# Moving the turned marks of the first edge pass from VectorE to ScalarE, and two additions within VectorE's step

## The edit

In this pass alone, ScalarE makes the turned marks, by two operations on all 1024 places (the absolute distance, and then one less that distance, cut at zero), at the head of its step and for the batch two ahead. VectorE's comparison goes. In VectorE's step the reduction of the node parts stands where it can follow the fourth addition, the fifth addition of a batch stands before the subtraction, the sixth ahead of the next weighing, and the seventh and eighth move up. The other kinds of pass keep their order.

```diff
@@ buffers
+        by_act = gat and beside is None
+        near = m.sb("near", [P, (4 if dot else 8) * P], F16) if dot or by_act else None
@@ ScalarE
+                def turn_whole(t, b):
+                    if lives(t):
+                        q = t // 2
+                        act.wait_ge(s_place[q % 2], q // 2 * 16 + 16)
+                        wait(act, s_turned, t)
+                        act.activation(near[:, :], place_row[q % 2][:, t % 2 * 8 * P:t % 2 * 8 * P + 8 * P], ACT.Abs, scale=-1.0, bias=c.lane_p[:, :]).then_inc(s_near, 1)
+                        act.wait_ge(s_near, t + 1)
+                        wait(act, s_at_node, t - 1)
+                        act.activation(turned[b][:, :], near[:, :], ACT.Relu, scale=-1.0, bias=1.0).then_inc(s_turned, 1)
...
                     else:
+                        if by_act:
+                            turn_whole(t + 2, b)
                         if guarded:
                             fading(t, b)
                         weights(t, b)
...
+                if by_act:
+                    turn_whole(0, 0)
+                    turn_whole(1, 1)
                 distances(0)
@@ VectorE, its step in this pass
+                    if gat:
+                        if t == 0:
                             sum_parts(t, b)
+                        add(t - 2, 5, -11, j)
                         weigh(t - 1, n, rp, 0)
-                        add(t - 2, 4, -12, j)
                         meet(t, b, ring)
-                        add(t - 2, 5, -11, j)
+                        add(t - 2, 6, -10, j)
                         weigh(t - 1, n, rp, 1)
                         leak(t, b)
-                        add(t - 2, 6, -10, j)
-                        if gat:
-                            join(t, b)
                         add(t - 2, 7, -9, j)
-                    weigh(t - 1, n, rp, 2)
-                    if guarded:
+                        join(t, b)
+                        weigh(t - 1, n, rp, 2)
                         scan_forward(t, b)
...
                         add(t - 1, 2, -6, j)
                         drop(t, b)
-                        turn(t + 2, b)
                         add(t - 1, 3, -5, j)
+                        sum_parts(t + 1, n)
                         widen(t, b)
                         top(t, b)
-                        if gat:
-                            sum_parts(t + 1, n)
+                        add(t - 1, 4, -4, j)
                         subtract(t, b)
+                        return
```

More of the change, by code:

```diff
@@ L1174, in attention_pass @@
         distance = m.sb("distance", [P, 8, P], F16)
-        near = m.sb("near", [P, 4 * P], F16) if dot else None
+        by_act = gat and beside is None
+        near = m.sb("near", [P, (4 if dot else 8) * P], F16) if dot or by_act else None
         argument = [m.sb(f"argument{b}", [P, NARG, H, 8]) for b in range(2)]
@@ L1569, in _ @@
             def _(dve):
-                windows = (Fours if dot else Windows)(nc, order, mybir.EngineType.DVE, -12, U)
+                windows = (Fours if dot else Windows)(nc, order, mybir.EngineType.DVE, -11 if by_act else -12, U)
                 def turn(t, b):
@@ L1809, in step @@
                         return
-                    else:
-                        if t == 0 or not gat:
+                    if gat:
+                        if t == 0:
                             sum_parts(t, b)
+                        add(t - 2, 5, -11, j)
                         weigh(t - 1, n, rp, 0)
-                        add(t - 2, 4, -12, j)
                         meet(t, b, ring)
-                        add(t - 2, 5, -11, j)
+                        add(t - 2, 6, -10, j)
                         weigh(t - 1, n, rp, 1)
                         leak(t, b)
-                        add(t - 2, 6, -10, j)
-                        if gat:
-                            join(t, b)
                         add(t - 2, 7, -9, j)
-                    weigh(t - 1, n, rp, 2)
-                    if guarded:
+                        join(t, b)
+                        weigh(t - 1, n, rp, 2)
                         scan_forward(t, b)
@@ L1834, in step @@
                         drop(t, b)
-                        turn(t + 2, b)
                         add(t - 1, 3, -5, j)
+                        sum_parts(t + 1, n)
                         widen(t, b)
                         top(t, b)
-                        if gat:
-                            sum_parts(t + 1, n)
+                        add(t - 1, 4, -4, j)
                         subtract(t, b)
+                        return
                     else:
+                        sum_parts(t, b)
+                        weigh(t - 1, n, rp, 0)
+                        add(t - 2, 4, -12, j)
+                        meet(t, b, ring)
+                        add(t - 2, 5, -11, j)
+                        weigh(t - 1, n, rp, 1)
+                        leak(t, b)
+                        add(t - 2, 6, -10, j)
+                        add(t - 2, 7, -9, j)
+                        weigh(t - 1, n, rp, 2)
                         add(t - 1, 0, -8, j)
@@ L1855, in _ @@
                         dve.memset(joined[b][:, :, :], 0.0).then_inc(s_ready, 1)
-                if not dot:
+                if not dot and not by_act:
                     turn(0, 0)
```

## The computation

```python
def _gat_layer(x, src, dst, W, a_src, a_dst, b, num_nodes):   # H = 4 heads, C = 64
    H, C = a_src.shape
    h = (x @ W).reshape(num_nodes, H, C)
    al_s = jnp.einsum('nhc,hc->nh', h, a_src)
    al_d = jnp.einsum('nhc,hc->nh', h, a_dst)
    logits = jax.nn.leaky_relu(al_s[src] + al_d[dst], 0.2)
    alpha = _segment_softmax(logits, dst, num_nodes)
    msg = h[src] * alpha[:, :, None]
    out = jax.ops.segment_sum(msg, dst, num_segments=num_nodes)
    return out.reshape(num_nodes, H * C) + b
```

## Baseline

| | |
|---|---|
| time, median of 3 | 8614.72 us (8607.03 to 8627.43) |
| the profiled execution | 8613.59 us, span 8611.9 us |
| first edge pass: first gather issued | 1087.33 us |
| last gather issued | 2140.50 us |
| busy from 1110 to 2160 us (1050 us) | VectorE 916.84, TensorE 826.62, GpSimd 776.58, ScalarE 411.15 us |
| granted TensorE clock in its ten parts | 0.72 to 0.83 |
| ScalarE waits there for the columns | 520.5 us, 103 times |
| ScalarE, one pass over 128x1024 | 1.06 us |

### One profiled run, no edit

One profiled execution on the slowest core, in us unless ns is written; L12 is line 12 of the kernel. 1 busy time (PEld: TensorE's weight loads), 2 busy tenths in 40 slices (PEclk: granted clock), 3 DMA queues, 4 the chain that ended last, 5 costly groups with the idle time before them and its releaser, 6 DMA issues. The chain is left out here.

```text
span 8611.9 us, 140883 instructions
## 1 busy us (share of the span) xinstructions
PE 5941.2 (69%) x34499; PEld 4143.3 (48%) x34499; DVE 5774.1 (67%) x17044; ACT 4577.6 (53%) x14176; POOL 5951.2 (69%) x6036
## 2 busy tenths in 40 slices
PE   7777777777688888677776788888754444455555
PEld 5444545454555555444443455555553333444444
DVE  8998688888799898666666799999942222211114
ACT  7898533333377777433332477777753333333332
POOL 7898477777477776377773377776657777577774
PEclk9999867877588788777778899898975555555556
DMA  1333244444244433344443466666522222111111
GB/s 50 113 116 104 91 134 138 136 135 126 67 108 103 123 108 87 110 133 131 133 133 101 146 188 185 184 188 184 162 72 53 53 53 53 41 27 27 27 27 44
DMA packets 481994, 902.95 MB, mean 105 GB/s; under 512 B 145314, under 2 KB 254780, under 8 KB 480828
## 3 DMA queue, kind: packets, MB, share of 16 engines
q0 software_dynamic: 226304, 550.69, 24.0%
q1 hardware_dynamic: 254908, 343.24, 12.6%
HBM read 820.41 MB, written 73.07 MB: 104 GB/s over the span
## 5 line engine op out<-in xcount | busy, mean ns | idle before, releaser
L1310 POOL DMA_INDIRECT all_Y<-table,all_row x3328 | 3276.4, 984 | 1326.1 <-issue 899.8
L1944 POOL DMA_INDIRECT all_Y<-table,all_row x1664 | 1570.1, 944 | 551.5 <-issue 506.5
L1960 PE MATMUL g1e_ps_u<-all_Y,g1e_onehot 128*128 128x128 f32 x1664 | 428.7, 439 | 618.0 <-DMA all_Y<-table,all_row 449.7
L1365 PE MATMUL be_ps_u<-all_Y,be_onehot 128*128 128x258 f32 x1664 | 649.6, 540 | 255.9 <-DVE all_acc L1611 249.2
L1994 DVE TENSOR_TENSOR all_acc<-all_acc,g1e_ps_u 128x128 f32 x832 | 238.9, 287 | 821.5 <-PE g1e_ps_u L1960 715.4
L1994 DVE TENSOR_TENSOR all_acc<-all_acc,g2e_ps_u 128x64 f32 x832 | 183.6, 221 | 847.4 <-PE g2e_ps_u L1960 740.6
L1960 PE MATMUL g2e_ps_u<-all_Y,g2e_onehot 128*128 128x64 f32 x1664 | 384.9, 408 | 508.3 <-DMA all_Y<-table,all_row 477.3
L1960 PEld LDWEIGHTS g1e_ps_u<-all_Y,g1e_onehot 128*128 128x128 f32 x1664 | 370.4, 328 | 676.2 <-issue 349.5
L1365 PE MATMUL a1e_ps_u<-all_Y,a1e_onehot 128*128 128x264 f32 x1664 | 687.2, 540 | 8.9 <-DVE all_acc L1611 7.9
L1960 PEld LDWEIGHTS g2e_ps_u<-all_Y,g2e_onehot 128*128 128x128 f32 x1664 | 350.2, 311 | 578.1 <-DMA all_Y<-table,all_row 347.1
L1365 PE MATMUL te_ps_u<-all_Y,te_onehot 128*128 128x264 f32 x1664 | 563.9, 448 | 89.3 <-DVE all_Y L1586 66.8
(11 more groups left out here) (573 smaller groups left out, 16289.0 us busy)
## 6 DMA issues: line engine op xcount, KB each, us to landing
all_Y<-table,all_row POOLq DMA_INDIRECT x4992, 2.5
a1e_place_row<-places_dst SPq DMA_DIRECT2D x52, 512.0 KB
a2e_place_row<-places_dst SPq DMA_DIRECT2D x52, 512.0 KB
be_place_row<-places_src SPq DMA_DIRECT2D x52, 512.0 KB
te_place_row<-places_src SPq DMA_DIRECT2D x104, 256.0 KB, 4.5
all_Y<-lows_dst SPq DMA_DIRECT2D x98, 256.0 KB
all_Y<-codes_dst SPq DMA_DIRECT2D x98, 256.0 KB
all_acc<-lows_src SPq DMA_DIRECT2D x49, 512.0 KB
```

Source lines behind the costliest of these rows:

```text
L1310: pool.indirect_dma_start(out=rows[:, r, k, :], out_offset=None, in_=table, in_offset=bass.IndirectOffsetOnAxis(ap=order.row[:, t * 8 + k: ...
L1365: pe.matmul(ps_u[k % 4][:, 0:R], onehot[b][:, k, :], rows[:, t % RING, k, WEIGHT0:value_c0 + HC] if dot else summand[:, b, k, :], start=Tr ...
L1944: pool.indirect_dma_start(out=rows[:, r, k, :], out_offset=None, in_=table, in_offset=bass.IndirectOffsetOnAxis(ap=order.row[:, t * 8 + k: ...
L1960: last = pe.matmul(ps_u[u][:, k * width:(k + 1) * width], onehot[b][:, k, :], rows[:, r, k, :], start=True, stop=True)
```

## Forecast, written ahead of the run

GpSimd's gathers, 10.03 us a batch, were taken to bound the first edge pass: of some 70 us off VectorE's chain only 26 us arrive, with nothing behind the pass overlapping them, giving 8589 us, range 8571 to 8606.

## Timing with the edit

Run time went up by 1.1%.

| | before | after |
|---|---|---|
| time, median | 8617.56 us (8607.03 to 8627.43, 4 runs) | 8709.26 us (8691.24 to 8725.49, 4 runs) |
| ratio | | 1.0106, 95% interval 1.0094 to 1.0118 |
| profiled execution, span | 8611.9 us | 8689.5 us |
| first edge pass, first to last sum of TensorE | 2178.7 - 1116.2 = 1062.5 us | 2284.9 - 1118.3 = 1166.6 us |
| "te", a later edge pass whose code the change leaves alone, the same way | 6235.8 - 4892.1 = 1343.7 us | 6313.3 - 4997.5 = 1315.8 us |

A forecast was written before the change was run, and what follows sets the result against it.

The forecast's parts named there:

- The register load every fourth step stays as it is: VectorE, first edge pass: with the register loads, the step of about 8.9 us becomes about 9.5 us.
- The two moved additions leave the chain, 0.68 us, and the step falls to about 8.9 us: VectorE's chain, first edge pass: two additions of 0.34 us each move into waits; step falls from 9.61 to about 8.9 us.
- Taking the comparison off VectorE gives nothing: VectorE before the wait for TensorE's columns: the 0.47 us comparison leaves, the reduction takes its place; nothing counted.
- ScalarE has room for two passes a batch: ScalarE, first edge pass: two operations of about 1.06 us a batch fit into its 520 us of waiting for columns.
- The gathers at 10.03 us a batch cap the gain at 26 us: GpSimd, first edge pass: gathers end at about 2131; last rows met at 2134 instead of 2160.3, 26 us gained.
- The strongest way to the other side: First edge pass: column wait or TensorE holds the step at 10.2 us, sums delayed 0.2 us a batch; about 8635 us.

The follow-up runs named there:

- ScalarE's part alone: Kernel before, with ScalarE making the turned marks and VectorE's comparison gone; VectorE's order and load from -12 stay: 8601.26 us, ratio 0.9981.

## Review

### Why the prediction was wrong

The main cause of the slowdown is one register load. Every fourth step VectorE loads 32 window numbers, which say where in SBUF the sums are added, into registers. The reordered step no longer needs number -12, so the change also made this load begin with number -11, at byte 20 instead of byte 16 of a 128-byte stretch of the row. It took 7.15 us instead of 2.10: 27 x 5.04 = 136 us on VectorE, for which GpSimd then waited 136.2 us instead of 35.9 and TensorE 126.2 us. With the same 32 numbers started at byte 16 and all else of the change kept, the loads took 2.10 us again and the kernel 8583.61 us instead of 8709.26. With the start moved to byte 20 in the kernel before and nothing else, the loads took 7.14 us and the kernel 8749.8 us beside 8616.4. A load that starts at byte 24 takes 7.15 us too, so what was fast are the starts at bytes 16, 32 and 96, all multiples of 16 as counted from the start of the row, and what was slow those at 20 and 24.

The Trainium skill, "Runtime: NRT & Kernel Launch", section "Instruction fetch mechanics", puts a register load at about 200 ns per register, even in bulk, and budgets with it the registers that the runtime loads. The slow loads of this kernel come near that figure (7146 / 32 = 223 ns each), the fast ones don't: 2102 / 32 = 66 ns. For these the measurement decides.

Step by step, as the prediction had it:

- **The register load every fourth step stays as it is: wrong, and this is the step that failed.** The prediction priced it by the rows of before (the 10.21 us of a batch beside the 9.61 us of a plain step) and took that for the new load as well. The change of one constant, -12 to -11, wasn't counted as moving anything. It cost 5.04 us a load.
- **The two moved additions leave the chain, 0.68 us, and the step falls to about 8.9 us: right for the shortest steps only.** From subtraction to subtraction the shortest plain step went from 9.61 to 8.91 us with the change as made and to 8.90 with the load put right. But the 78 plain steps of the pass averaged 9.79 us before, 9.51 after the change and 9.53 with the load put right, so 0.27 to 0.29 us of the 0.68 arrived. With the load put right VectorE waits 40.7 us in 86 places for the turned logits, which TensorE makes (1.7 us before, 2 places), and batches come every 10.05 us ((2144.8 - 1109.2) / 103), not 9.5. From 1110 to 2160 us TensorE was busy for 863.93 us there at a granted clock of 0.74, against 826.62 us at 0.77 before; what of the missing gain is the clock wasn't tried.
- **Taking the comparison off VectorE gives nothing: right.** With ScalarE's part alone a batch took 10.21 us, as before, and the wait for the columns grew from 22.5 to 40.2 us.
- **ScalarE has room for two passes a batch: right.** It still waits 379.0 us for the columns in the pass after the change, and 275.3 us with the load put right (520.5 us before); with ScalarE's part alone the pass is as long as before (1062.2 us against 1062.5).
- **The gathers at 10.03 us a batch cap the gain at 26 us: the cap stands, the 26 us were too many.** With the load put right, the gathers began at 1091.42 us and the last was issued at 2134.69, 10.04 us a batch ((2134.69 - 1091.42) / 831 x 8), and GpSimd never stood longer than its 0.3 us between two gathers. But VectorE, at 10.05 us a batch, did not close up to them: it waited for rows once, 0.6 us, and met the last ones 8.9 us behind the end of the gathers (2144.8 - 2135.9) and not 3. The gathers themselves began 4.1 us later in that trace and ended at 2135.9 us instead of 2131. So the last meeting came 15.5 us earlier than before (2144.8 against 2160.3), and the pass became 17.2 us shorter.
- **The strongest way to the other side** was said to be TensorE holding the step, 8635 us. TensorE does hold part of it, but that takes from the gain and makes nothing slower; the way that came true wasn't among those named.

The arithmetic of the pass closes so: the order of VectorE's step gives 17.2 us (1062.5 to 1045.3), and the slow loads cost 121.3 us of their 136 (1045.3 to 1166.6). On average the step with a load went from 11.77 to 16.50 us, which is 4.73 of the 5.04 us of each load, and the plain steps stayed as they were (9.53 and 9.51 us).

One thing stays open. With the load put right the kernel is 32.8 us faster than before, of which the pass explains 17.2 in the traces; the kernel with ScalarE's part alone is 15.1 us faster with no gain in the pass. So it is in part luck that the kernel with the load put right came near the predicted 8589 us. In both, the later pass "te", whose code the change leaves alone, was shorter than the 1343.7 us of before: 1330.3 and 1324.8 us, and 1315.8 us in the change as made. The kernel before with nothing but its load moved to byte 20 shows it too, with 1328.3 us, so it doesn't take ScalarE's passes or the new order. The granted TensorE clock over "te" was 0.91 before and 0.94 after:

```profile
4880.00:6236.00 1356.00, 1117.37 (x4771) 765.26 (x4769) 1258.88 (x2802) 1049.34 (x3199) 942.80 (x922) 0.91 0.63 183
```

```profile
4985.00:6313.00 1328.00, 1083.97 (x4769) 735.67 (x4769) 1247.85 (x2800) 1048.76 (x3199) 941.85 (x922) 0.94 0.63 187
```

(Columns: the stretch, its length, busy time and number of instructions of TensorE, its weight load, VectorE, ScalarE and GpSimd, granted clock, DMA share, GB/s.) Each kernel has one trace, and why the clock differs there stays open.

### What to carry to other kernels

When a change shifts a window of numbers that are loaded into registers, look at the byte it starts on: here a start at a multiple of 16 (bytes 16, 32 and 96 of a 128-byte stretch) cost 2.1 us for 32 numbers, the two others that were tried (20 and 24) 7.1 us. Such a load isn't counted as busy time; it shows as idle time of the engine, which the profile of the slow loads ends with "issue", and its own duration stands in the rows of the engine's queue. If a reordered step needs a first number that isn't on such a byte, shift the row by a copy once per pass; with that this kernel took 8583.61 us. And work that is taken out of a stretch which ends with another engine's answer may give nothing by itself: with the comparison alone gone from VectorE, the batch stayed at 10.21 us.

### What was not expected of the hardware

The same 32 values of 4 bytes took 2.10 us from byte 16, 7.14 us from byte 20 and 7.15 us from byte 24, with a spread over a pass of at most 0.27 us, whether ScalarE was busy or idle beside it. VectorE's loads from byte 32, in the last two passes, took 2.10 us. These four starts are VectorE's; TensorE's loads from byte 96 took 2.13 to 2.14 us in every trace (medians). Where the row itself starts in SBUF isn't in the traces.
